# Soft mixture of experts: fill weights by halves of the tokens, and a later start of GpSimd's first low words

**Profiler page.** How to read it: one execution, slowest core, us unless ns; L and a number is a source line. 1 busy time by engine, 2 the same in 40 slices (tenths; PEclk the granted TensorE clock), 3 DMA queues, 4 the chain that set the end, 5 groups by cost and what they waited for, 6 DMA issues and landing times. The chain is left out here.

```text
span 1919.0 us, 32646 instructions
## 1 busy us (share of the span) xinstructions
PE 1757.6 (92%) x12516; PEld 1206.2 (63%) x12516; DVE 1447.0 (75%) x1661; ACT 1173.2 (61%) x2107; POOL 369.9 (19%) x244
## 2 busy tenths in 40 slices
PE   6988989989999997999988899999999999999855
PEld 5877877457757775878776455555555555555524
DVE  6546643577899884565664799999999999997575
ACT  0333332577777764353531588888888888887373
POOL 4133120144445532232312000010010000000000
PEclk8999999999999998999989899999999999999887
DMA  9698780248866861122226855656666465540000
GB/s 358 256 350 326 273 301 1 93 161 294 319 236 243 312 237 46 68 72 69 72 36 112 170 94 123 120 100 111 118 114 115 95 120 107 104 73 8 1 0 22
DMA packets 171814, 279.78 MB, mean 146 GB/s; under 512 B 21854, under 2 KB 100478, under 8 KB 164494
## 3 DMA queue, kind: packets, MB, share of 16 engines
q1 hardware_dynamic: 170366, 277.52, 51.5%
q10 hardware_dynamic: 1296, 0.19, 0.1%
HBM read 187.07 MB, written 88.14 MB: 143 GB/s over the span
## 5 line engine op out<-in xcount | busy, mean ns | idle before, releaser
L2406 DVE TENSOR_REDUCE xn_peaks<-psum 128x2 f32<-128x1024 f32 x512 | 621.9, 1224 | 46.6 <-PE psum L2204 38.5
L2361 ACT ACTIVATE moe_mix_transposed<-psum 128x512 f32<-128x512 f32 x1024 | 552.9, 597 | 71.2 <-PE psum L2209 38.4
L2209 PE MATMUL psum<-xn_q_stack,xn_k_words 50*128 50x256 f32 x2048 | 377.3, 306 | 12.5 <-ACT y_normed L2331 5.6
L2209 PEld LDWEIGHTS psum<-xn_q_stack,xn_k_words 50*128 50x128 f32 x2048 | 249.7, 186 | 213.2 <-ACT moe_mix_transposed L2361 184.9
L2204 PE MATMUL psum<-xn_k_words,xn_q_stack 50*128 50x512 f32 x1024 | 373.3, 452 | 6.0 <-DMA xn_q_stack<-q_rows 3.8
L2241 PE MATMUL psum<-moe_mix_transposed,xn_v 128*32 128x256 f32 x4096 | 328.5, 392 | 1.9 <-issue 0.3
L2204 PEld LDWEIGHTS psum<-xn_k_words,xn_q_stack 50*128 50x128 f32 x1024 | 185.7, 185 | 14.2 <-DVE xn_peaks L2406 7.8
L934 POOL TENSOR_TENSOR mx_state<-mx_du,mx_b_all_channels 128x1024 f32<-128x1024 f32 x64 | 154.3, 2411 | 194.4 <-ACT mx_b_all_channels L1116 82.7
L1197 DVE TENSOR_TENSOR_SCAN mx_state<-psum,mx_state 128x1024 f32<-128x1024 f32 x64 | 146.2, 2285 | 49.4 <-ACT psum L1126 41.8
L324 PE MATMUL psum<-xw_ctx_natural,xw_weights_transposed 128*128 128x256 f32 x512 | 125.9, 392 | 13.5 <-DVE xw_weights_transposed L476 13.2
L2241 PEld LDWEIGHTS psum<-moe_mix_transposed,xn_v 128*32 128x32 f32 x4096 | 81.8, 108 | 74.4 <-issue 8.3
(11 more groups left out here) (351 smaller groups left out, 2549.6 us busy)
## 6 DMA issues: line engine op xcount, KB each, us to landing
xn_k_words<-k_words SPq DMA_DIRECT2D x384, 128.0 KB, 6.6
ctx_words<-xw_ctx_transposed_words SPq DMA_DIRECT2D x64, 512.0 KB
ctx_chunk_words<-ctx_words SPq DMA_DIRECT2D x64, 512.0 KB, 5.4
k_words<-ctx_k_words SPq DMA_DIRECT2D x128, 256.0 KB, 2.5
v_all<-ctx_v SPq DMA_DIRECT2D x32, 544.0 KB, 3.2
xn_v<-v_all SPq DMA_DIRECT2D x32, 544.0 KB, 4.8
xw_mask<-in_mask_BxSxS_ik SPq DMA_DIRECT2D x8, 2048.0 KB, 7.9
xw_ctx_natural<-in_ctx SPq DMA_DIRECT2D x32, 512.0 KB, 6.8
```

Of the source, the lines that this page charges most:

```text
L2209: return pe.matmul(PS[:, narrow_bank("exp", n, step, a), half * S:(half + 1) * S], K[n % XN_KSLOTS][narrow_rows(a), kt * P:(kt + 1) * P], ...
L2361: act.activation(t["weights"][:, step % 4, a, :, :], bank.rearrange("p (t s) -> p t s", t=2), ACT.Exp, scale=XN_SCALE).then_inc(s.taken, 1)
L2406: dve.tensor_reduce(t["peaks"][:, m % 2, q, :, c], PS[:, 2 * (x % 2):2 * (x % 2) + 2, :], AX.X, ALU.max).then_inc(s.top_read, 1)
```

**Starting point.**

| what | value |
|---|---|
| time, median of 3 runs | 1922.03 us (1918.44 to 1930.69) |
| the profiled execution's own time | 1920.83 us |
| its span | 1919.0 us |
| TensorE busy over the span | 1757.6 us (92%) |
| TensorE busy, 712 to 724 us | 8.55 of 12.00 us, granted clock 0.99 |
| TensorE busy, 724 to 731 us | 6.13 of 7.00 us, granted clock 0.52 |
| TensorE busy, 731 to 747 us | 9.08 of 16.00 us, granted clock 0.68 |
| TensorE busy, 747 to 780 us | 32.74 of 33.00 us, granted clock 1.00 |
| weights of a later expert (expert 2) scaled by VectorE | from 797.82 us, 1.41 us |

**Computes.**

```python
def _L0_ffn_ref(x, norm_gamma, slot_norm_gamma, slot_embeds, w1, b1, w2, b2):
    B, SEQ, DIM = (2, 1024, 256)
    E, S = (8, 128)
    HID = 4 * DIM
    ...
    xn = rmsnorm(x, norm_gamma)
    sn = rmsnorm(slot_embeds, slot_norm_gamma)
    logits = jnp.einsum('bnd,esd->bnes', xn, sn)
    dispatch = jax.nn.softmax(logits, axis=1)
    b, n, e, s = logits.shape
    combine = jax.nn.softmax(logits.reshape(b, n, e * s), axis=-1)
    slots = jnp.einsum('bnd,bnes->besd', xn, dispatch)
    h = jnp.einsum('besd,edh->besh', slots, w1) + b1[None, :, None, :]
    h = jax.nn.gelu(h, approximate=False)
    eo = jnp.einsum('besh,ehd->besd', h, w2) + b2[None, :, None, :]
    ...
    return out
...
x = x + _L0_ffn_ref(_layernorm(x, axis=-1), ...)
```

**Change tried.** For expert 0 the logits of a half start when that half's transposed tokens are there (before: both halves). For every expert each half of the logits signals for itself, the maximum is taken by halves, ScalarE waits for each half's maximum, the reciprocal and the scaling go by halves, each group of four tiles is transposed when its half is scaled, and the slot inputs of a pair of batches start when the group's copy is there. GpSimd waits for the last normalised tile ahead of its first low words, and no longer for the scan's output projection ahead of expert 1.

```diff
--- before.py
+++ after.py
@@ -1359,8 +1359,9 @@
 
 def moe_pool(k, t, s):
     for e in range(ME_E):
+        if e == 0:
+            k.pool.wait_ge(k.ln.y, NT * 3)
         if e == 1:
-            k.pool.wait_ge(k.mx_sems.out, NT)
             k.pool.memset(t["EO"][:, :, :, D:], 1.0)
         k.pool.wait_ge(s.w1h, e + 1)
         k.pool.tensor_tensor(t["w1"][:, 1, :, :], t["w1_raw"][:], t["w1"][:, 0, :, :].bitcast(F32),
@@ -1399,12 +1400,15 @@
     def logits(e):
 
         if e:
-            pe.wait_ge(s.lexp, 2 * e)
+            pe.wait_ge(s.lexp, 3 * e)
         for half in range(2):
+            if e == 0:
+                pe.wait_ge(s.st_dve, half + 1)
+                pe.wait_ge(s.st_act, half + 1)
             for kd in range(KD):
                 last = pe.matmul(PS[:, half, :], t["slotsT"][:, kd, e * P:(e + 1) * P],
                                  k.YT[:, kd, half * BANK:(half + 1) * BANK], start=(kd == 0), stop=(kd == KD - 1))
-        last.then_inc(s.lpe, 1)
+            last.then_inc(s.lpe, 1)
 
     def turn(n, sources):
         if n >= 2:
@@ -1414,8 +1418,8 @@
         last.then_inc(s.tpe, 1)
 
     def fill_turned(e):
-        pe.wait_ge(s.filled, B * (e + 1))
         for g in range(NT // 4):
+            pe.wait_ge(s.filled, B * e + B // 2 * (g + 1))
             turn(me_turn(e) + g, [t["fill"][:, e % 2, i * P:(i + 1) * P] for i in range(4 * g, 4 * g + 4)])
 
     def peaks_turned():
@@ -1427,19 +1431,20 @@
     def peaks_spread():
 
         pe.wait_ge(s.tcopy, me_turn(ME_E) + 2)
-        pe.wait_ge(s.lexp, 2 * ME_E)
+        pe.wait_ge(s.lexp, 3 * ME_E)
         for i in range(NT):
             last = pe.matmul(PS[:, i // 4, i % 4 * P:(i % 4 + 1) * P], t["mix_neg"][:, i:i + 1].to_broadcast([P, P]),
                              k.ident[:], start=True, stop=True)
         last.then_inc(s.lpe, 1)
 
     def slot_inputs(e):
-        pe.wait_ge(s.tcopy, me_turn(e) + 2)
         for c in range(KD):
             use = me_slot(e, c)
             if use >= 2:
                 pe.wait_ge(s.go, use - 1)
             for b in range(B):
+                if c == 0 and b % 2 == 0:
+                    pe.wait_ge(s.tcopy, me_turn(e) + b // 2 + 1)
                 for q in range(QT):
                     last = pe.matmul(PS[:, 6 + use % 2, b * P:(b + 1) * P], k.Y[:, b * QT + q, c * P:(c + 1) * P],
                                      t["fillT"][:, b * QT + q, :], start=(q == 0), stop=(q == QT - 1))
@@ -1470,8 +1475,6 @@
     slots_turned()
     tokens_turned()
     pe.wait_ge(s.st_slots, 4)
-    pe.wait_ge(s.st_dve, 2)
-    pe.wait_ge(s.st_act, 2)
     logits(0)
     fill_turned(0)
     slot_inputs(0)
@@ -1514,14 +1517,16 @@
         act.copy(t["w2"][:, 0, :, :], t["w2_raw"][:]).then_inc(s.w2h, 1)
 
     def fill_weights(e):
-        act.wait_ge(s.lneg, e + 1)
         if e >= 2:
             act.wait_ge(s.tpe, me_turn(e - 2) + 2)
         for b in range(B):
+            if b % 2 == 0:
+                act.wait_ge(s.lneg, 2 * e + b // 2 + 1)
             cols = slice(b * S, (b + 1) * S)
             last = act.activation(t["fill"][:, e % 2, cols], logits()[:, cols], ACT.Exp, bias=t["fill_neg"][:, e, b:b + 1],
                                   accum_out=t["fill_sum"][:, e, b:b + 1])
-        last.then_inc(s.lexp, 1)
+            if b % 2:
+                last.then_inc(s.lexp, 1)
 
     def raw_logits(e):
         act.copy(t["mixT"][:, e, :], logits()).then_inc(s.lexp, 1)
@@ -1591,19 +1596,22 @@
         return PS[:, 0:2, :].rearrange("p a n -> p (a n)")
 
     def fill_weights(e):
-        dve.wait_ge(s.lpe, e + 1)
-        dve.tensor_reduce(t["fill_neg"][:, e, :], logits().rearrange("p (b s) -> p b s", b=B), AX.X, ALU.max,
-                          negate=True).then_inc(s.lneg, 1)
-        dve.wait_ge(s.lexp, 2 * e + 1)
-        dve.reciprocal(t["fill_r"][:, e, :], t["fill_sum"][:, e, :]).then_inc(s.frec, 1)
-        dve.wait_ge(s.frec, e + 1)
-        for b in range(B):
-            f = t["fill"][:, e % 2, b * S:(b + 1) * S]
-            dve.tensor_scalar(f, f, t["fill_r"][:, e, b:b + 1], None, ALU.mult).then_inc(s.filled, 1)
+        for half in range(2):
+            dve.wait_ge(s.lpe, 2 * e + half + 1)
+            dve.tensor_reduce(t["fill_neg"][:, e, 2 * half:2 * half + 2], PS[:, half, :].rearrange("p (b s) -> p b s", b=2),
+                              AX.X, ALU.max, negate=True).then_inc(s.lneg, 1)
+        for half in range(2):
+            pair = slice(2 * half, 2 * half + 2)
+            dve.wait_ge(s.lexp, 3 * e + half + 1)
+            dve.reciprocal(t["fill_r"][:, e, pair], t["fill_sum"][:, e, pair]).then_inc(s.frec, 1)
+            dve.wait_ge(s.frec, 2 * e + half + 1)
+            for b in range(2 * half, 2 * half + 2):
+                f = t["fill"][:, e % 2, b * S:(b + 1) * S]
+                dve.tensor_scalar(f, f, t["fill_r"][:, e, b:b + 1], None, ALU.mult).then_inc(s.filled, 1)
 
     def peak(e):
 
-        dve.wait_ge(s.lexp, 2 * e + 2)
+        dve.wait_ge(s.lexp, 3 * e + 3)
         if e >= 2:
             dve.wait_ge(s.mix, e - 1)
         dve.tensor_tensor(t["peak"][:], t["mixT"][:, 0, :] if e == 1 else t["peak"][:], t["mixT"][:, e, :], ALU.max
@@ -1618,7 +1626,7 @@
 
     def shifted(e):
         if e == 0:
-            dve.wait_ge(s.lpe, ME_E + 1)
+            dve.wait_ge(s.lpe, 2 * ME_E + 1)
         dve.tensor_tensor(t["mixT"][:, e, :], t["mixT"][:, e, :], logits(), ALU.add).then_inc(s.mix, 1)
 
     def turned(n, dst):
```

**Outcome.** The edit hardly moved the run time (-0.43%).

| | before | after |
|---|---|---|
| time, median of 20 runs | 1924.61 us (1917.27 to 1936.03) | 1912.53 us (1901.00 to 1929.12) |
| ratio, with its 95% interval | | 0.9957 (0.9938 to 0.9976) |
| the profiled execution's own time | 1920.83 us | 1917.25 us |
| its span | 1919.0 us | 1915.4 us |

The change makes the kernel faster by 0.43%, 8.3 us of 1924.61, between 4.6 and 11.9 us by the interval. The two medians of the table lie 12.1 us apart (0.9937) and the two means 10.3 us (0.9947), so the size of the gain is known only roughly; the ratio with its interval is the figure used here. Single executions of one kernel differ by more than any of these, so the cause has to be read inside the stage and not from two spans. As a common origin I take the start of ScalarE's cast of expert 0's w1, which the change leaves alone (714.40 us before, 715.81 after); "origin + x" is counted from there.

The account below looks back on a forecast made before the run. No engine is full around the first expert; a serial chain from the last normalised tokens to expert 0's slot inputs sets the end. 3.4 + 3.4 = 6.8 us from 1922.0 gives 1915.2 us, range 1910 to 1921.

Parts of the forecast that it names:

- First term: Ahead of expert 0's logits: moving GpSimd's w1 pass behind the last normalised tile frees a held normalising instruction, 3.4 us.
- Second term: Expert 0, logits to slot inputs: by halves, two tiles scaled once GpSimd's w2 pass ends; slot inputs gain 3.4 us.
- the low clock of the logits I leave as it is: Expert 0's logits: their low clock, 6.10 us for eight passes, was taken as unchanged.
- Later experts: Experts after 0: nothing gained; TensorE reaches fill transposes after weights are ready; VectorE's extra 0.35 us fits inside 0.7 us.
- the feared way to slower: Held scaling and extra VectorE instructions exceed 0.7 us slack, TensorE waits in seven experts, low clock in expert 0: 1924 us.

**Why the prediction was right, and which steps missed.**

**Main cause of the gain.** The kernel is faster because the serial chain ahead of expert 0's hidden layer is shorter: GpSimd's pass over w1 no longer holds a normalising instruction on it (3.76 us before, 0.40 after), and by halves two of the four weight tiles go on as soon as GpSimd's pass over w2 ends. The hidden layer's products start 7.65 us earlier, counted in each kernel from the start of ScalarE's cast of expert 0's w1 (the origin), and 7.90 us are left when the next stage starts, in line with the 8.3 us of the ratio 0.9957. The forecast was 1915.2 us from 1922.0, a gain of 6.8 us.

**First term, 3.4 us: right.** The last tiles' normalisation starts 3.36 us earlier behind the origin (7.87 before, 4.51 after). The prediction said that a normalising instruction of 3.76 us was held by GpSimd's low-word pass and would take 0.40 us without it. It took 0.40 us in the kernel after, and in a kernel with GpSimd's later start as its only change; in a kernel with the halves but the early pass it took 3.76 us again. The pass and the hold go together. The Trainium skill, "SBUF — State Buffer", section "Who interferes with whom", states that a VectorE instruction in a two-port mode and a GpSimd instruction exclude each other for a whole instruction, whichever came first, and that a VectorE instruction with at most one SBUF input outside those modes is not affected. By that rule the trace agrees: beside a pass that had begun 0.91 us before it, a tensor_scalar from SBUF to SBUF was held for 3.4 us, while an addition with one operand in PSUM took its usual 0.42 us.

**Second term, 3.4 us: right in mechanism, slightly small in size.** The prediction let the scaling wait for the end of GpSimd's w2 pass and moved that pass by 3.4 us only. It moved by 3.8 us (from 14.63 to 10.84 us behind the origin), because ScalarE, which makes its high words, was free sooner: the last eight token transposes, which it copies out first, took 1.74 us instead of 2.19, at full clock. So two tiles were scaled at origin + 15.83 instead of the 16.3 forecast. From there to the slot inputs the prediction took 1.8 us, though the terms that it names (0.7 us for the other two tiles, 0.69 us for the copy) make 1.4; it was 1.96 us, with the transposes at clock 0.50. The slot inputs gained 7.13 us. A further 0.5 us came from the slot inputs themselves, 6.22 us before and 5.70 after, with the granted clock at 0.66 instead of 0.60.

**Missed: "the low clock of the logits I leave as it is".** They took 3.67 us instead of 6.10, at a granted clock of 1.00 (2.4 GHz) instead of a mix of both levels averaging 0.60. In the kernel before the clock had fallen ahead of the logits, during the last token transposes. Windows of the kernel before (length, busy time and count of each engine, granted clock, DMA share, GB/s):

```profile
722.40:723.40 1.00, 0.67 (x3) 0.29 (x3) 1.00 (x4) 1.00 (x3) 0.00 (x0) 1.00 0.52 188
723.40:724.40 1.00, 1.00 (x5) 0.82 (x6) 1.00 (x3) 1.00 (x3) 0.00 (x0) 0.73 1.05 430
724.40:725.40 1.00, 0.53 (x3) 0.13 (x1) 0.57 (x1) 0.67 (x2) 0.00 (x0) 0.50 0.82 336
```

What came before that fall were 2.58 us of idle TensorE, where the held normalisation had kept it waiting, and 0.88 us ahead of the last transposes; the 0.87 us just ahead of the logits came behind it. In the kernel after, the 2.58 us are gone, the other two gaps are 0.31 us each, and the clock is 1.00 until the logits are through. The Trainium skill, "TensorE: Matmul & The Clock Gate", section "What's actually happening", says that the array's clock is low by default and released by recent activity; the trace agrees in kind: with the 2.58 us of idle time the clock was down when the logits started, before the change and with the halves alone; without them it was still at 1.00 then, in the full change, in the kernel with the w2 pass moved too and with GpSimd's later start alone. In the full change the faster logits gave nothing: the scaling stood held by the w2 pass anyway, so they only waited longer. The faster token transposes gave the 0.4 us by which the w2 pass moved further than forecast. With GpSimd's later start alone, where nothing held the scaling, the logits took 5.37 us, and these 0.7 us did count.

**Missed by silence: the two terms aren't independent.** They were added as 3.4 + 3.4. GpSimd's later start alone brought the next stage 4.95 us forward, the halves alone 4.70 us, both together 7.90 us. Added in the forecast's order they are 4.95 and 2.95. Followed along the chain up to the hidden products, where it is 1.76 us, the overlap comes in three places. By the start of the fill transposes it is 0.64 us (4.53 and 2.39 us alone, 6.28 together): there the w2 pass sets when the scaling can go on, and faster logits wait. From there to the slot inputs it is 1.02 us: the eight transposes took 1.41 and 1.38 us with either part alone, at a granted clock of 0.73 and 1.00, but 1.97 us at 0.50 before and with both. The last 0.10 us lies in the slot inputs. So more than half of it goes with the clock of one short group of instructions, read from one execution of each kernel. The totals say less: the ratio was 0.9988 (0.9965 to 1.0011) for the start alone and 0.9968 (0.9946 to 0.9990) for the halves alone, too wide to rank them.

**What the change left on the chain.** In the kernel after, the first two tiles' scaling takes 3.92 us and TensorE idles 5.20 us behind it. With the w2 pass also moved behind the scaling, those tiles took 0.61 us, the hidden products started another 5.56 us earlier, and the ratio to the kernel before was 0.9925 (0.9893 to 0.9958). That pass was forecast as the thing that ends the scaling's wait, and this confirms it. The same kind of hold stands in the hidden layer of every later expert, in both kernels. Timeline of the kernel before, expert 2:

```profile
812.55 4.62 POOL L1369 TENSOR_TENSOR moe_w_words<-moe_w,moe_w_words 128x2048 fp32r<-128x2048 f32 x1 [14.27 <-ACT moe_w_words L1514]
...
814.58 2.87 DVE L1652 CAST moe_hidden_words<-moe_hidden 128x512 fp32r<-128x512 f32 x1 [3.64 <-ACT moe_hidden L1576]
...
819.01 4.38 PE L156 MATMUL psum<-moe_slot_input_words,moe_w_words 128*128 128x512 f32 x18 [1.45 <-ACT moe_hidden L1576]
```

In expert 0 such a cast meets no pass and takes 0.43 us, and TensorE doesn't wait there. In experts 1 to 6 it waits 1.45 us each, 8.7 us in all. No run moved these passes.

**Later experts: right in the outcome.** The prediction expected nothing from them, since TensorE reaches the fill transposes in its own order after the weights are ready. From expert 1's logits to expert 7's the kernel takes 194.92 us before and 194.91 us after; the weights' lead over the transposes shrank from 0.7 to 0.5 us. Of the feared way to slower one half came true: the first two tiles, ready earlier by halves, met GpSimd's w1 pass and were held, 2.32 us instead of 0.61. The other half, that the lead runs out, did not.

What stays open: why with GpSimd's later start alone, whose logits start 0.57 us later behind the origin than in the full change (7.59 against 7.02), the clock fell over part of them. The runs show it beside a longer gap ahead (0.89 against 0.31 us), in one profiled execution, the longest of that kernel (1940.52 us), and no run varied the gap alone.

**What to carry to other kernels.**

When a short VectorE instruction from SBUF to SBUF shows several microseconds beside a GpSimd instruction, its price is a hold: look where the GpSimd pass ends, then ask which of the two is needed later, and let that one wait. Work done "as early as possible" on an idle engine is not free if it holds another engine's part of a serial chain. And before adding two savings on one chain, ask which wait ends last once the first is made: here the parts were worth 4.95 and 4.70 us alone and 7.90 together.

**What the runs showed of the hardware that was not expected.**

The granted clock over expert 0's eight logits products was 1.00 in the full change and in the kernel with the w2 pass moved as well, 0.68 with GpSimd's later start alone, 0.63 with the halves alone and 0.60 before; their time was 3.67, 3.67, 5.37, 5.81 and 6.10 us. Windows over the logits of the kernel before, and then of the kernel after:

```profile
725.80:731.90 6.10, 6.10 (x8) 2.32 (x8) 0.00 (x0) 3.15 (x3) 2.87 (x1) 0.60 0.00 0
```

```profile
722.83:726.50 3.67, 3.67 (x8) 1.41 (x8) 0.88 (x2) 3.64 (x5) 3.48 (x1) 1.00 0.00 0
```

Between the full change and GpSimd's later start alone, the logits' start behind the origin differs by 0.57 us and their time by 1.7 us, in one execution each. Where another wait hides them, as in the full change, such microseconds are worth nothing.

The hold ends close to the end of the GpSimd pass. In the kernel after, the two held tiles end at 731.64, 0.49 us behind the pass's end at 731.15, and need 0.61 us when not held, so the first was released about 0.1 us before the recorded end. The normalising instruction of the kernel before ended 0.15 us behind its pass and needs 0.40 us, which makes about 0.25 us, and the cast at 814.58, which needs 0.43 us, ended 0.28 us behind its pass. These are estimates from the recorded times.
